# Mamba: the output product of a step, its store and its square move into the next half step, behind the turn of the next inputs

## What was changed

On TensorE, `y_out` of a half moves from the end of that half into the next half, behind `turn` and ahead of `ssd`. On ScalarE, the store and the square move to the start of the next half, where the instruction order stays what it was across the two halves. The last half of an image gets its own `y_out`, store and square at the end. The waits inside the moved functions are unchanged.

```diff
@@ TensorE
                     if left >= d:
                         turn(n + d, ahead)
+                    if n - 1 + d > b * NK:
+                        y_out(n - 1 + d, ahead)
                     ssd(n, d)
...
                     y_turn(n, d, left == 0)
-                    y_out(n, d)
...
                         half((b + 1) * NK - left, d, left)
+                y_out((b + 1) * NK, 1)
@@ ScalarE
+                def y_rest(n, d):
+                    i = (n - 1) % NK
+                    c = i if d == 0 else NK - 1 - i
+                    y_store(n, d, slice(c, c + 1))
+                    y_square(n, d, slice(c, c + 1))
+
                 def half(n, d, left, c):
+                    before = n - 1 + d
+                    if before > b * NK:
+                        y_rest(before, 1 - d)
                     if left > 0:
                         front_silu(n + 1, d)
...
                         front_z(n + d + 1, 1 - d)
-                    y_store(n, d, c)
-                    y_square(n, d, c)
...
+                y_rest((b + 1) * NK, 1)
```

## What the kernel has to compute

```python
def _mamba3(x, in_proj, conv_w, conv_b, A_log, dt_bias, D, norm_w, out_proj):
    zxbcdt = x @ in_proj
    z, xbc, dt = jnp.split(zxbcdt, [D_INNER, D_INNER + CONV_DIM], axis=-1)
    ...
    conv = sum((xp[:, i:i + l, :] * conv_w[:, i] for i in range(K))) + conv_b
    xbc = jax.nn.silu(conv)
    xh, Bm, Cm = jnp.split(xbc, [D_INNER, D_INNER + D_STATE], axis=-1)
    ...
    y = _ssd(xh, dt, A, Bm, Cm) + xh * D[None, None, :, None]
    yg = y.reshape(b, l, D_INNER) * jax.nn.silu(z)
    yn = yg * jax.lax.rsqrt(jnp.mean(yg * yg, -1, keepdims=True) + EPS) * norm_w
    return yn @ out_proj
```

## The kernel as it stood

| what | value |
|---|---|
| time, median of 3 runs | 6325.26 us (6323.37 to 6327.88) |
| the profiled execution, its own time | 6326.06 us |
| its span | 6324.1 us |
| TensorE busy | 5709.3 us (90%) |
| VectorE busy | 4848.2 us (77%) |
| ScalarE busy | 3988.3 us (63%) |
| GpSimd busy | 3923.7 us (62%) |

### Its profile

The page is one execution under the profiler, slowest core; times in us unless marked ns, Lnnn a source line. Parts: engine busy times, 40 slices in busy tenths (PEclk is TensorE's granted clock), DMA queues, the critical chain, the costliest instruction groups (busy, mean ns, idle before and its releaser), DMA issues.

```text
span 6324.1 us, 86358 instructions
## 1 busy us (share of the span) xinstructions
PE 5709.3 (90%) x29244; PEld 2456.7 (39%) x29244; DVE 4848.2 (77%) x10232; ACT 3988.3 (63%) x8996; POOL 3923.7 (62%) x2909
## 2 busy tenths in 40 slices
PE   6999988997999998899799999889979999978987
PEld 1222225664322222566432222256642222225664
DVE  7888827887788882788788888278868888827885
ACT  1788774654288877566428787755633878765654
POOL 1888883553188888355319888745531988864543
PEclk7999997997799999899779999999977999998997
DMA  2455550000155554000015555400002555530000
GB/s 57 105 114 113 110 107 15 1 1 1 41 110 112 116 110 100 15 1 1 1 48 116 112 112 109 92 15 1 1 1 55 118 110 112 113 80 2 1 1 14
DMA packets 80936, 386.58 MB, mean 61 GB/s; under 512 B 20328, under 2 KB 33520, under 8 KB 39024
## 3 DMA queue, kind: packets, MB, share of 16 engines
q0 software_dynamic: 46080, 335.56, 25.1%
q1 hardware_dynamic: 34416, 45.50, 2.8%
HBM read 10.86 MB, written 8.39 MB: 3 GB/s over the span
## 4 chain that ended last, share of the span: by engine, by line
PE 71%; DVE 10%; ACT 10%; DMA 3%; issue 2%; POOL 2%; SPq 0%; ACTq 0%; POOLq 0%; DVEq 0%
PE PS L545 14%; PE PS L572 13%; PE PS L522 12%; DVE SM L1252 5%; PE PS L647 4%; PE PS L773 3%; PE PS L680 3%; PE PS L701 3%; PE PS L677 3%; ACT AR L904 3%; PE PS L682 3%; PE PS L685 2%; PE PS L670 2%; DVE XT L1451 2%; DMA XH<-AR 2%
## 5 line engine op out<-in xcount | busy, mean ns | idle before, releaser
L866 ACT ACTIVATE AR<-PS,SM 128x512 f32<-128x512 f32 x4096 | 2486.6, 689 | 830.7 <-PE PS L572 796.9
L1252 DVE TENSOR_REDUCE SM<-PS 128x1 f32<-128x512 f32 x4096 | 2530.1, 682 | 377.9 <-PE PS L522 376.9
L522 PE MATMUL PS<-KST,QST 96*128 96x512 f16 x3072 | 1296.1, 425 | 21.2 <-issue 17.8
L1070 POOL TENSOR_TENSOR AR<-AR 128x2048 f32<-128x2048 f32 x304 | 1180.7, 3884 | 61.2 <-ACT AR L866 36.9
L1070 POOL TENSOR_TENSOR XH<-XH,AR 128x2048 f32<-128x2048 f32 x304 | 1179.3, 3879 | 59.1 <-ACT AR L866 34.7
L572 PE MATMUL PS<-QST,KST 98*128 98x512 f16 x3072 | 1136.0, 385 | 71.4 <-ACT AR L866 69.3
L545 PE MATMUL PS<-AR,XT 128*32 128x512 f32 x8192 | 1092.5, 605 | 16.2 <-ACT SM L851 14.8
L572 PEld LDWEIGHTS PS<-QST,KST 98*128 98x128 f16 x3072 | 287.8, 97 | 1070.8 <-ACT AR L866 880.0
L1087 POOL TENSOR_SCALAR AR<-AR,ConvW 128x128 f32<-128x128 f32 x512 | 303.3, 604 | 638.7 <-ACT AR L902 638.7
L1355 DVE SCALAR_TENSOR_TENSOR AR<-PS,ConvW,AR 128x128 f32<-128x128 f32 x1536 | 420.8, 345 | 142.7 <-ACT AR L904 142.7
L522 PEld LDWEIGHTS PS<-KST,QST 96*128 96x128 f16 x3072 | 303.5, 99 | 575.5 <-DVE SM L1252 375.7
(11 more groups left out here) (236 smaller groups left out, 8693.8 us busy)
## 6 DMA issues: line engine op xcount, KB each, us to landing
AR<-AR POOLq DMA_DIRECT2D x160, 1024.0 KB, 6.9
XH<-AR POOLq DMA_DIRECT2D x160, 1024.0 KB, 7.0
KST<-AR SPq DMA_DIRECT2D x96, 128.0 KB, 2.4
QST<-QS SPq DMA_DIRECT2D x288, 32.0 KB, 1.9
X<-x SPq DMA_DIRECT2D x16, 512.0 KB, 7.9
out<-AR SPq DMA_DIRECT2D x4, 2048.0 KB, 6.3
SM<-QS SPq DMA_DIRECT2D x96, 32.0 KB, 1.8
QST<-MR SPq DMA_DIRECT2D x48, 4.0 KB, 1.7
```

Source lines behind the costliest of these rows:

```text
L522: mm(PS[:, c % NM, :], QST[t % 3][0:QROWS, h, 128 * qs:128 * qs + 128], KST[0:QROWS, h, kg * 512:kg * 512 + 512], start=True, stop=True).t ...
L866: A(PR[:, (t * NK + kt) % SLOTS, h, :], PS[:, SCORES + (t * UNITS + u) % NS, :], ACT.Exp, scale=SC[:, 2:3]).then_inc(probs_ready, 1)
L1070: g_.tensor_tensor(ACCP[t % 2], ACCP[t % 2], probs, ALU.add).then_inc(pool_added, 1)
L1252: v.tensor_reduce(MX[t % 2][:, h * 4 + qs, kg:kg + 1], PS[:, PLACE["max", t, n] % NM, :], AX.X, ALU.max).then_inc(wide_done, 1)
```

## A guess before measuring

The prediction set a Mamba half at 6.29 us on TensorE, 6.22 in the ScalarE loop and at least 6.03 on VectorE; 0.58 us gained, times 250 or so, is about 145 us, giving 6180 us, range 6160 to 6225.

## Timing with the edit

The edit saved 2.6% of the run time.

The changed kernel took 6163.36 us (median of 4 runs, 6148.58 to 6166.47) against 6324.32 us before (median of 4, 6322.5 to 6327.88: the three runs known before and a fourth): a ratio of 0.974, with a 95% interval of 0.9723 to 0.9757. It is 161 us faster. The profiled execution took 6165.9 us, with a span of 6163.9 us.

The account below looks back on a forecast made before the run.

Parts of the forecast that it names:

- The cause of the gain: Mamba stage: TensorE idles before the output product for ScalarE's copy, 155.7 us over the kernel; the next inputs' turn fills that pause.
- the gain of a half: Each Mamba half on TensorE falls from 6.91 to 6.29 us; with some jostling, 0.58 us gained a half.
- jostling: Three loops within 0.3 us of each other in a Mamba half disturb one another a little, so 0.58 us is taken.
- second limit close by: Beside TensorE's 6.29 us a Mamba half, the second loop comes to 6.22 us and VectorE needs at least 6.03 us.
- the loop over ScalarE at 6.22 us: Front product, ScalarE's front work, copy, output product and state products; loses the turn's 0.69 us and comes to 6.22 us.
- VectorE's bare 6.03 us: VectorE, busy 87.29 of 100 us, needs at least 6.03 us for each Mamba half.
- The number of halves: Mamba stage: 64 halves in each of 4 images, 256 in all; the gain is counted 250 or so times.
- The store, the square and the front product: Mamba half: store, 0.36 us after its product, comes no later; front product waits for store and square but comes over 2 us after.
- The forecast way to a slower kernel: Late product holds ScalarE at the store before VectorE's tanh; each half grows 0.1 us, to 6350 us; slower has chance 0.02.

## Afterwards

### Why the prediction was right in its direction and short in its size

The prediction was 6180 us, range 6160 to 6225; the median was 6163.36 us, near the lower end of the range, and the interval of the ratio (0.9723 to 0.9757, or about 6149 to 6171 us on the 6324.32 us before) reaches below it. The cause of the gain was named rightly; one term of the sum was too small, and a small loss elsewhere was not in it. The two misses have opposite signs, so the total looks nearer than the sum was: that part is luck.

**The main cause.** TensorE used to idle in each of 256 halves until ScalarE had done its front work and then copied the turned y out of PSUM, with the turn of the next inputs standing ready behind the output product. The change puts that turn into the pause: a half fell from 6.91 to 6.20 us and the kernel from 6324.32 to 6163.36 us. Three things show that this is the gain. In the kernel before, the chain of waits (1150 to 1170 us) runs from the front product over ScalarE's front work and copy to the output product and on, with nothing of VectorE in it, so it was not VectorE getting the turned inputs earlier. With the turn computed once more in the old kernel's pause and everything else as it was, the kernel took 6325.93 us against 6325.65, so the pause holds a whole turn for nothing. With only the two transposes of the inputs (a slot of 0.22 us) ahead of the product, the half fell by 0.23 us to 6.68 and the kernel took 6274.97 us.

**The step that missed: the gain of a half, put at 0.58 us.** It was 0.70 to 0.71 us (6.91 to 6.20), or 171.6 us over the Mamba stages instead of 145. The prediction took the 0.62 us of idle time that the trace prints before the output product and rounded it down for jostling. But that idle time runs from the printed end of the matmul before, and printed matmul lengths overlap in a full stream: in the changed kernel the turn of y is printed with 0.44 us, yet the next matmul starts 0.28 us after it (1151.31 to 1151.59). Counted from start to start, the distance from the turn of y to the output product was 1.06 us and had to be 0.28, so 0.78 us were free. That is just what the turn takes from its first start to the output product (1151.59 to 1152.37), and the run with the extra turn kept the 1.06 us exactly. The turn too was put at 0.69 us, from one printed end to another; from start to start it was 0.78 in the kernel before as well (1152.56 to 1153.34). The page "Perfetto Trace Analysis" of the Trainium skill, section "Tensor Engine Instruction (MATMUL, LD_WEIGHTS)", says that a matmul's end is an estimate from the size of the instruction and not an observed one; this case's trace fits that, with 0.44 us printed for a slot of 0.28, though no row here shows where a matmul truly ended.

**Where the rest of a half went.** In one half of each kernel (turn of y at 1150.95 us before, at 1151.31 us after), start to start, the distance from the turn of y to the output product stayed at 1.06 us, now filled with the turn. The distance from the output product to the state products lost the turn's 0.78 us (1.33 to 0.55), and the state products up to the front product another 0.10 (2.68 to 2.58; why is not shown), while the step ahead of the log decays grew by 0.24 us (0.43 to 0.67), since TensorE now waits there for VectorE's gated sum. 6.91 - 0.78 - 0.10 + 0.24 = 6.27 us, that half's length; the one of the other direction took 6.13. Without any wait for VectorE, TensorE's own work would give 6.91 - 0.78 - 0.10 = 6.03 us (an estimate from the same distances). The forecast of a second limit close by was right in kind, but it was taken to be the loop over ScalarE at 6.22 us and VectorE's bare 6.03 us. The chain of waits now goes through VectorE in every other half, and with 0.50 us of TensorE's work left out (the product with D) the half fell by only 0.06 us, to 6.14. There the chain ran through VectorE's SiLU products and gated sum (2.3 us), TensorE's log decays and turn of y (1.1 us) and ScalarE's copy, exponentials, store, square and tanh (2.7 us). So the next limit is a loop of dependent work over the three engines, and not the busy sum of one.

**The number of halves.** About 250 fits: 171.6 us at 0.70 us each are 245 of the 256 halves.

**What was not in the sum.** 11.4 us of the gain are missing outside Mamba, 7.4 of them between attention and Mamba, where the instructions are the same. That stretch took 107.7, 99.4, 96.2 and 100.2 us in the four images before, at granted clocks of 0.65, 0.73, 0.73 and 0.69, and 99.7, 106.0, 98.3 and 106.9 us after, at 0.71, 0.65, 0.76 and 0.66. It is long where the clock was low. The same stretch took 418.9 us in the run with the turn computed twice and 416.0 us in the one with only part of the turn ahead, against 403.5 before and 410.9 after, so it varies by more than those 7.4 us between kernels whose work there is the same. Whether the change moved it lastingly stays open: the four runs of the changed kernel span 18 us, and no run holds the clock still. Without the 11.4 us the kernel would have taken some 6152 us (an estimate, 6163.36 - 11.4), below the stated range.

**The store, the square and the front product.** The prediction expected no delay, and none came: ScalarE's instruction order is the same in both kernels, and the store started 0.25 us after its product's printed end (1153.08 to 1153.33), where before it was 0.36 us. The front product starts 1.44 us after the square's sum is read out (1154.06 to 1155.50), not over 2 us as was said, but without waiting. The forecast way to a slower kernel, ScalarE held at the store and so the tanh late for VectorE, did not occur.

### What to carry to other kernels

When an engine that works in order waits for another engine's copy, look behind the waiting instruction for work whose inputs are ready. Moved ahead, it gives back its own slot until something else becomes the limit: here a slot of 0.22 us moved gave 0.23 us a half, and one of 0.78 us gave 0.70. Size such a pause on TensorE by the distance between starts, in a full stretch and at the pause, not by the printed idle time. Ahead of taking more work off the same engine, measure what stands next: here 0.50 us less on TensorE gave 0.06 us.

### What the runs showed of the hardware that was not expected

The clock. With the product with D left out, 0.50 us less of TensorE's work in each half, the fourth image's Mamba stage ran at a granted clock of 0.50 (1.2 GHz) throughout: from 5700 to 6000 us TensorE was busy for 300 of 300 us and the clock did not rise, and the stage took 639.4 us instead of 396.4. Ahead of it, between 5500 and 5600 us, TensorE was busy for 9 to 18 us of each 20, at granted clocks between 0.50 and 0.85. The 16 Mamba stages in the profiles of the other four kernels come out of a like stretch (0.52 to 0.68 in the 20 us ahead of the first output product), and all 16 stand at 1.00 (2.4 GHz) in the 20 us from that product on. The first three images of the kernel without the product stood at 0.83, 1.00 and 0.84 there, and at 1.00 in the 40 us behind. What made the difference is not known, nor is it shown that the work left out caused it. But a kernel with less work came out 227 us slower, with a stage 243 us longer at half the clock, so an experiment that leaves work out is read stage by stage, with the granted clock of each beside it.
